# Even heads on partitions 0 to 63 and odd heads on 64 to 127 in a fused transformer layer

### What does this kernel compute?

```python
x = L0_attn_X                                  # (4, 512, 128)
Qr, Kr = rope(layernorm(x) @ W_q.T), rope(layernorm(x) @ W_k.T)    # per head
scores = einsum('bhqd,bhkd->bhqk', Qr, Kr) * DH ** (-0.5)
pattern = softmax(where(causal, finfo.min, scores))
x = x + merge_heads(pattern @ Vh) @ W_o.T
h = silu(layernorm(x) @ wg.T) * (layernorm(x) @ wu.T)              # wg, wu, wd: int32 / 127
x = x + h @ wd.T
```

### What does the change do?

`qx` and `kx` hold a pair of heads in each column block: the even head in partitions 0 to 63, the odd one in 64 to 127. A score matmul names only 48 rows (natural pass) or 51 (turned pass) of its half. The mask's sum over 128 rows becomes two sums over 64 rows, each for 64 of the 128 keys. The rows between are never read, so `qx` and `kx` are not cleared, nor are the max rows zeroed for each batch. A step of several heads now takes heads of one half, which makes twelve natural steps of eleven. GpSimd clears and fills `v_aug` before its first root. Loads from DRAM and the transfer of the max rows go in two halves, and the rows of minus one for the first four heads are sent after the copies.

```diff
+HALF = 64
+PAIRS = H // 2
+NAT = ([(3, a, 1) for a in range(4)] + [(2, a, 1) for a in range(4)]
+       + [(1, 0, 2), (1, 1, 2), (0, 0, 2), (0, 1, 2)])
 STS = ([[(a, 0, 0)] for a in range(4)] + [[(a, 1, 0), (a, 3, 384)] for a in range(4)]
-       + [[(2 * p, 2, 0), (2 * p + 1, 2, 256)] for p in range(2)])
+       + [[(e, 2, 0), (e + 2, 2, 256)] for e in range(2)])
...
-        mask16 = sb("mask16", [P, P], BF16)
-        minus, zeros = sb("minus", [P, T], BF16), sb("zeros", [P, T], BF16)
-        qx, kx = sb("qx", [P, H, T], BF16), sb("kx", [P, H, T], BF16)
+        cut = sb("cut", [P, 2 * P + HALF], BF16)
+        minus = sb("minus", [P, T], BF16)
+        qx, kx = sb("qx", [P, PAIRS, T], BF16), sb("kx", [P, PAIRS, T], BF16)
...
-        CLEARED = 9
+        CLEARED = 5
...
-                pe.matmul(o3[:, :, P * j:w], ident16[:, :],
-                          mask16[:, :].unsqueeze(1).broadcast_to([P, n, P]) if n > 1 else mask16[:, :].unsqueeze(1),
-                          start=True, stop=False, skip_group_check=True)
+                r0 = HALF * (a0 % 2)
+                half, rows = slice(r0, r0 + HALF), slice(r0, r0 + XR)
+                ones = cut[half, 2 * P:2 * P + HALF].unsqueeze(1)
+                for s in range(2):
+                    k0 = P * j + HALF * s
+                    pe.matmul(o3[:, :, k0:k0 + HALF], cut[half, P * s:P * s + P],
+                              ones.broadcast_to([HALF, n, HALF]) if n > 1 else ones,
+                              start=(s == 0), stop=False, skip_group_check=True)
                 for a in range(n):
-                    h = UH * g + a0 + a
-                    mm = pe.matmul(o3[:, a, :], qx[:, h, P * j:P * j + P], kx[:, h, 0:w],
+                    pair = UH // 2 * g + a0 // 2 + a
+                    mm = pe.matmul(o3[:, a, :], qx[rows, pair, P * j:P * j + P], kx[rows, pair, 0:w],
                                    start=False, stop=True, skip_group_check=True)
...
             def st_step(u, b, g, i):
                 if i == 0:
-                    pe.wait_ge(m_in[g % 2], 16 * (G // 2 * b + g // 2 + 1))
+                    pe.wait_ge(m_in[g % 2], 32 * (G // 2 * b + g // 2 + 1))
                 ago = back(ST_SEQ, g * NS + i)
                 if not (isinstance(u, int) and u * NS + i < ago):
                     pe.wait_ge(exp_done, u * NS + i + 1 - ago)
                 for a, kb, c in STS[i]:
-                    h = UH * g + a
-                    mm = pe.matmul(st_b[ST_SEQ[g * NS + i]][:, c:c + T - P * kb], kx[:, h, P * kb:P * kb + P],
-                                   qx[:, h, P * kb:T], start=True, stop=True)
+                    rows = slice(HALF * (a % 2), HALF * (a % 2) + XR + MR)
+                    pair = UH // 2 * g + a // 2
+                    mm = pe.matmul(st_b[ST_SEQ[g * NS + i]][:, c:c + T - P * kb], kx[rows, pair, P * kb:P * kb + P],
+                                   qx[rows, pair, P * kb:T], start=True, stop=True)
...
-            pe.wait_ge(ones_in, 32)
             for i in range(NN):
-                a = NAT[i][1] + NAT[i][2] - 1
-                pe.wait_ge(act_in, a + 1 if a < 2 else a + 3)
-                pe.wait_ge(dve_in, min(a, 1) + 1)
+                pair = NAT[i][1] // 2 + NAT[i][2] - 1
+                pe.wait_ge(act_in, pair + 1)
+                pe.wait_ge(dve_in, pair + 1)
                 nat_step(0, 0, i)
+            pe.wait_ge(ones_in, 64)
...
-            dve.wait_ge(clear_done, 6)
-            for s in range(2):
-                dve.tensor_copy(kx[0:XR, s, :], pick_b[1][0][64 * s:64 * s + XR, :]).then_inc(dve_in, 1)
+            for pair in range(2):
+                dve.tensor_copy(kx[0:HALF + XR, pair, :], pick_b[1][pair][0:HALF + XR, :]).then_inc(dve_in, 1)
...
-            def row_copy(w, a):
-                act.activation((qx, kx)[w][0:XR, a, :], pick_b[w][a // 2][64 * (a % 2):64 * (a % 2) + XR, :],
+            def row_copy(pair):
+                act.activation(qx[0:HALF + XR, pair, :], pick_b[0][pair][0:HALF + XR, :],
                                ACT.Copy).then_inc(act_in, 1)
             xn_T(0)
             for w in range(2):
                 for n in range(2):
                     cast(0, w, n)
-            act.wait_ge(clear_done, 7)
             act.wait_ge(picked, 1)
-            for a in range(UH):
-                row_copy(0, a)
-            act.wait_ge(picked, 2)
-            for a in range(2, UH):
-                row_copy(1, a)
+            for pair in range(2):
+                row_copy(pair)
...
-            clear(zeros[:, :])
             clear(pick[:, :, :, :, :].rearrange("p w n a c -> p (w n a c)").bitcast(F32))
-            kf = kx[:, :, :].rearrange("p h t -> p (h t)").bitcast(F32)
-            clear(kf[:, 0:H * T // 4])
-            pool.wait_ge(clear_done, 1)
-            root(0, mean_var[:, 0:NB, 1], rstd[:, 0:NB], ln1, rs1_done)
-            clear(kf[:, H * T // 4:H * T // 2])
-            clear(qx[:, :, :].rearrange("p h t -> p (h t)").bitcast(F32))
-            root(2, mean_var[:, NB:2 * NB, 1], rstd[:, NB:2 * NB], ln1, rs1_done)
-            for n in range(2):
-                wait(split[0], 2 * n + 2)
-                pool.tensor_tensor(parts[:, 0, 2, :] if n else rest[:, 0, :], rest[:, 0, :], parts[:, 0, n, :],
-                                   ALU.subtract).then_inc(split[0], 1)
             clear(v_aug[:, :, :, :])
             pool.wait_ge(clear_done, CLEARED - 1)
             va = v_aug[:, :, :, :].rearrange("p k (t s a) e -> p (k t) s a e", t=2, s=2)
             for s in range(2):
                 last = pool.memset(va[:, :, s, :, 16 * s + DH:16 * s + DH + 1], 1.0)
             last.then_inc(clear_done, 1)
+            root(0, mean_var[:, 0:NB, 1], rstd[:, 0:NB], ln1, rs1_done)
+            root(2, mean_var[:, NB:2 * NB, 1], rstd[:, NB:2 * NB], ln1, rs1_done)
+            for n in range(2):
+                wait(split[0], 2 * n + 2)
+                pool.tensor_tensor(parts[:, 0, 2, :] if n else rest[:, 0, :], rest[:, 0, :], parts[:, 0, n, :],
+                                   ALU.subtract).then_inc(split[0], 1)
...
-                    sp.dma_start(qx[XR:XR + MR, 8 * t:8 * t + 8, :], zeros[0:24, :]).then_inc(pair_in[t], 16)
                 for dst, scr, done in ((qx, q_scr, scr_q), (kx, k_scr, scr_k)):
                     sp.wait_ge(done, n)
                     h0 = UH if isinstance(b, int) and b + t == 0 else 8 * t
-                    sp.dma_start(dst[0:XR, h0:8 * t + 8, :],
-                                 scr[b, DH * h0:64 * t + 64].rearrange("(h i) t c -> (i t) h c", i=DH)
-                                 ).then_inc(pair_in[t], 16)
+                    heads = scr[b, DH * h0:64 * t + 64].rearrange("(h e i) t c -> e (i t) h c", e=2, i=DH)
+                    for e in range(2):
+                        sp.dma_start(dst[HALF * e:HALF * e + XR, h0 // 2:4 * t + 4, :],
+                                     heads[e]).then_inc(pair_in[t], 16)
...
-                sp.dma_start(qx[XR:XR + MR, UH * g:UH * g + UH, :], mT[:, :]).then_inc(m_in[g % 2], 16)
+                rows = 3 * UH // 2 * NB
+                for e in range(2):
+                    sp.dma_start(qx[HALF * e + XR:HALF * e + XR + MR, 2 * g:2 * g + 2, :],
+                                 mT[rows * e:rows * e + rows, :]).then_inc(m_in[g % 2], 16)
...
-            sp.wait_ge(clear_done, 6)
-            sp.dma_start(kx[XR:XR + MR, 0:8, :], minus[0:24, :]).then_inc(ones_in, 16)
-            sp.dma_start(kx[XR:XR + MR, 8:16, :], minus[0:24, :]).then_inc(ones_in, 16)
+            sp.wait_ge(clear_done, 2)
+            for e in range(2):
+                sp.dma_start(kx[HALF * e + XR:HALF * e + XR + MR, 2:PAIRS, :],
+                             minus[0:MR * (PAIRS - 2), :]).then_inc(ones_in, 16)
...
-                sp.wait_ge(clear_done, 7)
                 load_pair(0, t)
+                if t == 0:
+                    sp.wait_ge(dve_in, 2)
+                    for e in range(2):
+                        sp.dma_start(kx[HALF * e + XR:HALF * e + XR + MR, 0:2, :],
+                                     minus[0:2 * MR, :]).then_inc(ones_in, 16)
```

More of the change, by code:

```diff
@@ L41 @@
 MR = 3
-NAT = [(3, a, 1) for a in range(4)] + [(2, a, 1) for a in range(4)] + [(1, 0, 2), (1, 2, 2), (0, 0, 4)]
+HALF = 64
+PAIRS = H // 2
+NAT = ([(3, a, 1) for a in range(4)] + [(2, a, 1) for a in range(4)]
+       + [(1, 0, 2), (1, 1, 2), (0, 0, 2), (0, 1, 2)])
 STS = ([[(a, 0, 0)] for a in range(4)] + [[(a, 1, 0), (a, 3, 384)] for a in range(4)]
-       + [[(2 * p, 2, 0), (2 * p + 1, 2, 256)] for p in range(2)])
+       + [[(e, 2, 0), (e + 2, 2, 256)] for e in range(2)])
 NN, NS = len(NAT), len(STS)
@@ L109, in layer_kernel @@
         w_ffn = sb("w_ffn", [P, 3, HID])
-        const = sb("const", [P, 2 * T + P])
-        cos, sin, mask = const[:, 0:T], const[:, T:2 * T], const[:, 2 * T:2 * T + P]
+        const = sb("const", [P, 2 * T + 2 * P + HALF])
+        cos, sin = const[:, 0:T], const[:, T:2 * T]
```

(37 more changed lines are left out.)

### Where does the old version spend its time?

The page is one execution under the profiler, slowest core; times in us unless marked ns, Lnnn a source line. Parts: engine busy times, 40 slices in busy tenths (PEclk is TensorE's granted clock), DMA queues, the critical chain, the costliest instruction groups (busy, mean ns, idle before and its releaser), DMA issues.

```text
span 260.5 us, 4932 instructions
## 1 busy us (share of the span) xinstructions
PE 226.4 (87%) x1582; PEld 111.4 (43%) x1582; DVE 178.7 (69%) x364; ACT 126.0 (48%) x260; POOL 99.3 (38%) x194
## 2 busy tenths in 40 slices
PE   7284779999679999799799999798999999998785
PEld 2132244343315454344255363434463543555365
DVE  2948689987526687968547688768577786832564
ACT  4012715574805565475517382738075645647231
POOL 7717012965400429461402275643113524044110
PEclk9759999999959999999979999999999999999999
DMA  6602583032800070307401343037013400001001
GB/s 205 215 0 45 129 151 42 9 117 87 162 3 2 2 127 2 122 3 192 57 4 40 75 53 123 0 125 123 2 40 73 56 6 1 1 4 40 3 0 40
DMA packets 16650, 16.16 MB, mean 62 GB/s; under 512 B 1752, under 2 KB 15288, under 8 KB 16632
## 3 DMA queue, kind: packets, MB, share of 16 engines
q1 hardware_dynamic: 16632, 15.93, 26.2%
HBM read 8.59 MB, written 6.95 MB: 60 GB/s over the span
## 4 chain that ended last, share of the span: by engine, by line
PE 52%; DMA 15%; DVE 11%; ACT 7%; issue 6%; POOL 6%; SPq 2%; DVEq 0%; ACTq 0%; POOLq 0%
PE o L229 13%; DMA kx<-k_scr 10%; PE nat L202 8%; PE st L215 6%; PE nat L197 6%; PE misc L257 5%; ACT pT L752 4%; DVE xn L533 4%; PE misc L298 3%; PE misc L246 3%; DMA k_scr<-parts 3%; PE misc L290 3%; DVE m_row L511 3%; POOL pT L916 2%; POOL parts L932 1%
## 5 line engine op out<-in xcount | busy, mean ns | idle before, releaser
L511 DVE TENSOR_REDUCE m_row<-nat 128x1 f32<-128x512 f32 (+3 forms) x176 | 109.5, 640 | 41.8 <-PE nat L202 39.8
L752 ACT ACTIVATE pT<-st 128x512 f32<-128x512 f32 x160 | 86.2, 604 | 44.9 <-PE st L215 44.5
L916 POOL TENSOR_SCALAR_AFFINE_SELECT pT<-pT 128x512 f32<-128x512 f32 (+1 forms) x80 | 41.3, 543 | 73.5 <-ACT pT L752 73.4
L202 PE MATMUL nat<-kx,qx 128*128 128x512 bf16 (+3 forms) x256 | 64.5, 304 | 0.0
L215 PE MATMUL st<-qx,kx 128*128 128x512 bf16 (+3 forms) x256 | 56.5, 300 | 2.0 <-ACT pT L752 1.0
L197 PE MATMUL nat<-mask,ident 128*128 128x128 bf16 (+2 forms) x176 | 43.8, 249 | 11.7 <-DMA kx<-k_scr 6.7
L229 PE MATMUL o<-pT,v_aug 128*32 128x256 f32 (+3 forms) x512 | 49.6, 464 | 0.7 <-POOL pT L916 0.7
L197 PEld LDWEIGHTS nat<-mask,ident 128*128 128x128 bf16 x176 | 17.0, 97 | 62.9 <-DVE m_row L511 27.3
L215 PEld LDWEIGHTS st<-qx,kx 128*128 128x128 bf16 x256 | 22.6, 98 | 19.1 <-issue 8.8
L202 PEld LDWEIGHTS nat<-kx,qx 128*128 128x128 bf16 x256 | 23.8, 98 | 8.7 <-issue 1.0
L257 PE MATMUL misc<-xnT,w_proj 128*128 128x512 f32 (+1 forms) x32 | 19.2, 706 | 0.8 <-ACT xnT L756 0.8
(11 more groups left out here) (107 smaller groups left out, 220.5 us busy)
## 6 DMA issues: line engine op xcount, KB each, us to landing
qx<-q_scr SPq DMA_DIRECT2D x7, 384.0 KB
kx<-k_scr SPq DMA_DIRECT2D x7, 384.0 KB
q_scr<-parts SPq DMA_DIRECT2D x3, 384.0 KB, 2.4
k_scr<-parts SPq DMA_DIRECT2D x3, 384.0 KB, 2.6
x_sb<-in_x SPq DMA_DIRECT2D x1, 768.0 KB, 7.2
q_scr<-parts SPq DMA_DIRECT2D x3, 256.0 KB, 2.7
k_scr<-parts SPq DMA_DIRECT2D x3, 256.0 KB, 2.9
out<-x SPq DMA_DIRECT2D x3, 256.0 KB, 2.4
```

Source lines behind the costliest of these rows:

```text
L202: mm = pe.matmul(o3[:, a, :], qx[:, h, P * j:P * j + P], kx[:, h, 0:w], start=False, stop=True, skip_group_check=True)
L511: dve.reduce_max(m_row[:, g % 2, NB * a0 + j:NB * (a0 + n - 1) + j + 1:NB], nat_b[NAT_SEQ[g * NN + i]][:, 0:n * w].rearrange("p (a k) -> p ...
L752: act.activation(pT[:, g % 2, i, 0:w], st_b[ST_SEQ[g * NS + i]][:, 0:w], ACT.Exp, scale=SCALE).then_inc(exp_done, 1)
L916: pool.affine_select(out=v, in_=v, compare_op=ALU.is_ge, fill=0.0, base=0, pattern=[[0, hi - lo], [1, P]], channel_multiplier=-1).then_inc ...
```

### How long did it take before?

| what | value |
|---|---|
| time, median of 3 runs | 263.8 us (263.38 to 264.48) |
| profiled execution's span | 260.5 us |
| busy: PE, DVE, ACT, POOL | 226.4, 178.7, 126.0, 99.3 us |
| chain that ended last, by engine | PE 52%, DMA 15%, DVE 11%, ACT 7%, POOL 6% |
| PE busy in 12 to 35 us | 15.63 of 23 us, granted clock 0.82 |
| PE busy in 60 to 118, 118 to 176, 176 to 230 us | 52.05, 53.95, 51.66 us |
| PE wait for `kx` from DRAM | 6.7 us in 4 waits |

### What happened to the run time?

Change in run time: +1.8%.

The changed kernel took 268.5 us (median of 4 runs, 267.0 to 272.5) against 263.6 us (263.4 to 264.5) for the kernel before; the ratio is 1.018, with a 95% interval of 1.011 to 1.025. The forecast was 257 us, within 249 to 264, so it had the wrong sign and its range missed the time.

What follows compares the result with a forecast made beforehand. The prediction took the start's chain of waits and TensorE's columns and gaps in the body as deciding. From 263.8 us it took 7.5 for the start and added 1, giving 257 us, range 249 to 264; faster 0.82.

Steps and rivals of the forecast that it cites:

- the start: Chain of waits up to the first scores: normalisations, projections and copies to `qx` get shorter, about 7.5 us saved.
- the body: Everything behind the first scores, where TensorE is busy nearly throughout: 1 to 2 us gained over 16 groups.
- the four normalisations of the first batch: At the start, without GpSimd's clears of `kx` and `qx` beside them: 1.2 us for 5.83, 4.6 us saved.
- The projections: Eight matmul records at the start, 6.74 us: started soon after the warm-up, some at the high clock, 1 to 2 us saved.
- The copies to `qx`: At the start, ScalarE's four copies in 2.44 us become two, saving 1.2 us.
- The step that failed: Body sum: net 0.25 us saved per group, 0.1 us on the path in each of 16 groups, 1 to 2 us.
- More mask matmuls: In the body, thirteen more small mask matmuls per head group, costing some 0.4 us of TensorE.
- The twelfth row maximum: In the body, twelve row maxima for eleven per head group, an estimated 0.15 us of VectorE.
- A change between the 64-row shape and float32 matmuls on 128 rows: In the body, if each tile-shape change costs 0.10 us, some ten more per group cost 1 us.
- Heads do overlap: In the body, even and odd heads may run at once: a quarter of 5 us of score columns, 1.3 us per group.
- The transfers: Max rows sent as two transfers and the dropped zero fill roughly cancel, so no net change.
- strongest way to be slower: Heads do not overlap: 1.55 us added in each of 16 groups, half hidden, ending at 269 us; slower 0.11.

### Why was the prediction wrong?

The prediction put 7.5 us of gain on the start and a loss of about 1 us on the body (everything behind the first scores), 257 us in all. The measured time was 268.5 us for 263.6 us. The start came as forecast, and the body gave back 12.5 us.

**Main cause: TensorE's clock.** Feeding the score matmuls 48 to 64 rows instead of 128 makes the granted clock fall to its lower level in stretches where it stayed at full before. The mean fell from 0.961 to 0.910, and the time at 1.2 GHz rose from 20 to 48 us. The run that shows it kept the old kernel and cut only the rows of its score matmuls, from 128 to 65: the clock went to 0.911 and the time from 262.5 to 271.2 us, while groups of heads that ran at full clock took the same time as before (timed from GpSimd's first copy of one group's row maxima to that of the next: 12.35 for 12.31 us in the fifth, and 34.36 us for the last three together in both). The 63 rows left out held only zeros. When the clock falls varies between executions of one kernel (the mean was 0.941 to 0.967 over seven of the old one), but the four with 65 rows, at 0.911 to 0.922, all lie outside of that. The changed kernel's first fall, at 26.8 us, cannot be put down to the rows alone: the kernel with 65 rows lost its clock at 27.1 us ahead of any score matmul, and had it back after 3.4 us, where the changed kernel needed 13.7 us.

How much of the loss this is can be estimated. Behind the first score matmul the changed kernel was at the low level for 47.8 us and the kernel before for 10.2. Over seven executions of the kernel before, each us at the low level went with 0.26 to 0.30 us of time, so the 37.6 us more stand for an estimated 10 to 11 of the 12.5 us that the body gave back.

That busy time alone does not decide was seen in a pair of kernels with extra matmuls of the same columns, on 128 rows or on 32. In both the clock fell near 27.5 us, and TensorE was busy for 9.6 and 10 of the 10 us from 28 us on. With 128 rows the full clock was back at 37.8 us, with 32 rows at 68.4 us. A second pair, with extra matmuls on all rows or on half of them, had been busy for 6.7 and 6.8 us of 7.7 us when at 25.7 us the clock fell in the one on half the rows and stayed at 1.00 in the other. Both pairs are one execution of each kernel.

The page "TensorE: Matmul & The Clock Gate" of the Trainium skill, part 1, says that the chip sets TensorE's clock by how busy it has been. The trace agrees that the clock falls after stretches of waiting (in the kernel before, at 71.6 us, in a wait of 6.7 us for k rows); but by busy time alone the two kernels of each pair should have had much the same clock, and the measurement decides.

**The start: right.** The forecast was that the four normalisations of the first batch, slowed by GpSimd's clearing of `qx` and `kx`, would fall from 5.83 to 1.2 us; they took 1.11 us. They had not all been slowed alike: the first two both ended at 11.6 to 11.7 us, right after the last clear did at 11.56 us, and the other two took 0.33 us each. The projections, forecast to gain 1 to 2 us from a better clock, took 3.9 us for 6.7 (the clock was at its low level from 10.2 to 20.4 us before and at full after), but behind them the engine waited for VectorE, whose chain began only when `x_sb` had landed at 10.7 us. The copies to `qx` were forecast at half and took 1.08 us for 2.44. The first matmul of the natural pass came 7.3 us earlier, against 7.5 forecast.

**The step that failed** is the sum for the body: "Net 0.25 us, less than half of it on the path: 0.1 us in each of 16 groups". It put the rows that a score matmul feeds at nothing and priced matmuls by columns and count at a fixed clock. It had seen that the clock was low in the start before and could win 1 to 2 us there, and it did not ask whether the same clock, in a body full of short waits, would hold with half the rows. From the first natural pass to the first stores of batch 1 the kernel lost 9.2 us, with the clock at 0.50 from 30 to 38 us.

**Its terms at full clock.** Six groups, timed in that way, ran at full clock in both kernels. They took 11.04, 12.31, 12.55, 10.14, 11.36 and 12.87 us before and 11.20, 12.88, 13.09, 10.65, 11.12 and 13.14 us after: 0.3 us more on average, where the prediction had 0.1 us on the path. That would be 5 us in 16 groups for its 1 to 2, and the transfers, below, gave about as much back. More mask matmuls, forecast at 0.4 us per group, cost next to nothing on the path: four natural steps beside value matmuls start at 87.17, 88.54, 89.87 and 91.66 us after, and at 87.05, 88.41, 89.74 and 91.44 us before; the last gap holds a projection pair. The twelfth row maximum added 1.2 us of VectorE's busy time over 16 groups, 0.08 us each for 0.15 forecast. A change between the 64-row shape and float32 matmuls on 128 rows costs 0.19 us a block (1.06 us in the chain for 0.87), where the prediction had 0.10 us a change from the masks behind value matmuls; that term was about right. "TensorEngine Tiling (Array Packing)" of the Trainium skill, Key Properties, states that changing the tiling mode drains TensorE, and the trace agrees.

**Heads do overlap, and it brings little.** Two natural steps of even and odd heads, before (the first steps of the second group) and after (those of the first):

```profile
37.68 0.38 PE L202 MATMUL nat<-kx,qx 128*128 128x512 bf16 x1
...
37.95 0.38 PE L202 MATMUL nat<-kx,qx 128*128 128x512 bf16 x1
```

```profile
22.60 0.38 PE L197 MATMUL nat<-kx,qx 48*128 48x512 bf16 x1
...
22.72 0.38 PE L197 MATMUL nat<-kx,qx 48*128 48x512 bf16 x1
```

The second 512-column matmul starts 0.27 us behind the first before and 0.12 us after. The forecast was 1.3 us saved per group. What the overlap gives shows against a kernel with all heads on the same half, which took 295.4 us (289.1 to 300.5) with the old start: in the fifth group, at full clock in both, TensorE was busy 12.82 us there and 11.98 us with the heads on two halves, 0.84 us less, but the group took 12.99 and 12.88 us. The rest became waits; over the whole kernel TensorE's waits for row maxima went from 2.8 us in 10 before to 6.7 us in 20 after. Against the kernel before, busy 12.03 us in that group, almost nothing was saved.

**The transfers: a gain that was not forecast.** The prediction let them cancel. In the chain, the wait for the k rows of a batch was 6.7, 6.9 and 6.5 us before (batches 1, 2 and 3) and 4.3 us for batch 1 and 4.1 us for batch 3 after; that of batch 2 is no longer in it. Of these:

```profile
121.14 6.90 DMA kx<-k_scr
...
176.06 6.45 DMA kx<-k_scr
```

```profile
182.12 4.07 DMA kx<-k_scr
```

The zero fill, whose issue took 0.76 us ahead of the q rows, is gone, and the rows now land on both halves of the partitions. Which of the two brings the gain no run tested. The two groups in which the k rows of batches 1 and 3 are awaited, with as much time at the low clock in both kernels, went from 17.8 to 15.7 us and from 14.1 to 12.9 us; in that of batch 2, from 16.0 to 12.7 us, some of the difference is clock.

The prediction's own strongest way to be slower, 269 us, came close to the time by chance: it needed heads that do not overlap, and they do.

### What carries over to other kernels?

A matmul on half the rows takes as long as one on all of them (0.38 us for 512 columns in both kernels), and where TensorE also waits it can cost the engine its clock, even where the rows spared are all zeros. Read the granted clock window by window before and after such a change, not only the mean. A saving in a stretch where another engine sets the pace becomes a wait. Large fills on GpSimd beside VectorE's first work are worth moving in any case: here that was 4.7 us.

### What did the runs show of the hardware?

- VectorE can stand still through GpSimd's fills: two normalisations started at 6.4 and 6.7 us and ended only at 11.6 and 11.7 us, after fills of `kx` and `qx` that ended at 11.56 us; without the fills each of the four took 0.34 to 0.35 us.
